# GpSimd's second bias addition behind its wait, and waits on VectorE's router steps in every round

### Which function is being tuned?

```python
# x: (16, 64, 112, 112)
x = x + conv_gate(_ln_c(x))      # norm over channels; channel max and mean -> 3x3 conv -> sigmoid scale
t = tokens(x)                    # one token of 64 channels per pixel
n = _ln_t(t)                     # norm over the 64 channels again
p = softmax(n @ router_w + router_b)            # 8 experts
top_p, top_i = top_k(p, 2); top_p /= sum(top_p)
y = einsum("bnd,edc->bnec", n, expert_w) + expert_b
t = t + einsum("bnk,bnkc->bnc", top_p, y[top_i])   # the two chosen experts of each token
```

### What does the change do?

It does two things. GpSimd's `logits_biased(r, 1)` of step 7 leaves `router` for a new function `router_late`, which the body calls after the second `vector_place` of the step (place 15 there) and before the units of the next step. And `vector_place` now waits at the odd places of `HALF_END` (13 to 27) in the rounds 2 to 7 too; at even places it still waits in round 8 alone. Round 1 has a body of its own without such waits. No operation is added or taken away.

```diff
@@ vector_place
             if r <= PAIRS and place in ROOT_END:
                 b_done(eng, r, B_DVE, ROOT_END[place])
-            if r == PAIRS and place in HALF_END:
+            if place in HALF_END and (r == PAIRS or place % 2 == 1) and r <= PAIRS:
                 b_done(eng, r, B_DVE, HALF_END[place])
@@ router (GpSimd)
                 elif step == 6:
                     logits_scaled(r, 1)
-                elif step == 7:
-                    logits_biased(r, 1)
                 elif step == 9:
...
+            def router_late(r, step):
+
+                if step == 7:
+                    logits_biased(r, 1)
+
@@ early_body
                     router(r, step)
+                    router_late(r, step)
@@ body
                     if ahead:
                         vector_place(pool, r, 2 * step + 1)
                     if tail:
                         router_tail(r - 1, step)
+                    if Bp:
+                        router_late(r, step)
                     if ahead:
                         scale_unit(r, v + 1, 0)
                         scale_x(r, v + 1)
```

### What does the profiler show before the change?

How to read it: one execution, slowest core, us unless ns; L and a number is a source line. 1 busy time by engine, 2 the same in 40 slices (tenths; PEclk the granted TensorE clock), 3 DMA queues, 4 the chain that set the end, 5 groups by cost and what they waited for, 6 DMA issues and landing times.

```text
span 1414.0 us, 33097 instructions
## 1 busy us (share of the span) xinstructions
PE 1310.5 (93%) x11750; PEld 620.3 (44%) x11750; DVE 1267.5 (90%) x1527; ACT 1052.3 (74%) x3950; POOL 1055.1 (75%) x643
## 2 busy tenths in 40 slices
PE   8865989999899998999899998999989998999998
PEld 8864434444344443444344443444434333333332
DVE  6787899989999899998989899998999988998887
ACT  5678878888799897988888887998879644444442
POOL 6335686778678786777958777787867779787985
PEclk9955999999999999999999999999999999999999
DMA  6442556767567675576666666676756556656774
GB/s 223 131 139 58 167 172 197 211 189 213 171 184 222 187 212 177 171 234 193 188 194 198 197 202 184 190 211 195 205 171 187 158 163 169 186 161 186 206 207 145
DMA packets 85845, 259.97 MB, mean 184 GB/s; under 512 B 13744, under 2 KB 13744, under 8 KB 85680
## 3 DMA queue, kind: packets, MB, share of 16 engines
q1 hardware_dynamic: 85680, 257.85, 61.3%
HBM read 206.42 MB, written 51.38 MB: 182 GB/s over the span
## 4 chain that ended last, share of the span: by engine, by line
PE 67%; DVE 14%; issue 8%; ACT 2%; POOL 0%; DVEq 0%; ACTq 0%; POOLq 0%
PE moe L571 40%; PE tm L496 10%; PE gb L517 9%; DVE gx L717 8%; PE tm L556 2%; PE tm L510 2%; PE moe L565 2%; PE tm L595 1%; DVE stats L694 1%; DVE ge L739 1%; DVE u L842 1%; DVE ot L730 1%; ACT sq L1004 1%; DVE oh L764 1%; DVE early_s L694 1%
## 5 line engine op out<-in xcount | busy, mean ns | idle before, releaser
L571 PE MATMUL moe<-gx,wc 128*64 128x448 f32 x3584 | 814.1, 558 | 0.0
L717 DVE TENSOR_TENSOR gx<-gb,xd 128x896 f32<-128x896 f32 x672 | 710.4, 1085 | 80.1 <-PE gb L517 73.3
L1249 POOL TENSOR_TENSOR gx<-gs,xd 128x896 f32<-128x896 f32 x224 | 469.6, 2096 | 231.9 <-ACT gs L1042 207.3
L1004 ACT ACTIVATE sq<-xct 112x64 f32<-112x64 f32 x1400 | 338.3, 245 | 8.5 <-DVE early_s L704 2.1
L1042 ACT ACTIVATE gs<-gb 128x896 f32<-128x896 f32 x224 | 205.2, 916 | 185.4 <-PE gb L517 179.2
L571 PEld LDWEIGHTS moe<-gx,wc 128*64 128x64 f32 x3584 | 222.6, 137 | 207.6 <-issue 165.3
L1004 ACT ACTIVATION_READ_ACCUMULATOR sq<-xct 112x1 f32 x1400 | 265.3, 190 | 0.0
L1266 POOL TENSOR_TENSOR tt<-xc,a1s 128x896 f32<-128x896 f32 x112 | 237.4, 2120 | 6.2 <-issue 4.5
L517 PE MATMUL gb<-s,cg 32*128 32x448 f16 x1792 | 177.5, 363 | 64.7 <-DVE gx L717 62.8
L517 PEld LDWEIGHTS gb<-s,cg 32*128 32x128 f16 x1792 | 48.1, 91 | 395.8 <-DVE gx L717 357.2
L496 PE MATMUL tm<-rhs,xa 64*112 64x74 f32 x2800 | 190.0, 278 | 10.6 <-ACT logit_mean L989 5.4
(11 more groups left out here) (95 smaller groups left out, 1119.5 us busy)
## 6 DMA issues: line engine op xcount, KB each, us to landing
xd<-in_x_dram SPq DMA_DIRECT2D x448, 224.0 KB, 4.0
xa<-in_x_dram SPq DMA_DIRECT2D x112, 448.0 KB, 4.3
xc<-in_x_dram SPq DMA_DIRECT2D x112, 448.0 KB, 4.5
out_dram<-ot SPq DMA_DIRECT2D x112, 448.0 KB, 3.4
gx<-in_const_g_dram SPq DMA_DIRECT2D x1, 384.0 KB, 5.4
cf<-in_const_f_dram SPq DMA_DIRECT2D x1, 333.5 KB, 2.8
cf<-in_L_ffn_expert_b_dram SPq DMA_DIRECT2D x12, 1.0 KB
gx<-in_L_ffn_expert_w_dram SPq DMA_DIRECT2D x1, 128.0 KB, 5.2
```

The costliest lines, as they stand in the source:

```text
L571: last = pe.matmul(moe[b * CH:(b + 1) * CH, c, 0:HALF], wc[:, k * CH:(k + 1) * CH], gx[:, u, b, :], start=False, stop=(k == KT - 1), skip_ ...
L717: dve.tensor_tensor(gx[:, i, :, :], gb[:, 2 * slot:2 * slot + 2, 0:HALF], xd[:, v % 2, :, c * HALF:(c + 1) * HALF], ALU.mult).then_inc(sca ...
L1004: last = act.activation(sq[:, n, :], xct[:, step % 2, n, :], ACT.Square, accum_out=to[:, 1, lo + n:lo + n + 1])
L1249: pool.tensor_tensor(gx[:, ND + j, :, :], gs[:, j, :, :], xd[:, v % 2, :, j * HALF:(j + 1) * HALF], ALU.mult).then_inc(scaled_p, 1)
```

### How long did it take before?

| | before |
|---|---|
| median of 3 runs | 1416.53 us |
| the profiled execution | 1415.82 us |
| span of its profile | 1414.0 us |
| PE busy | 1310.5 us (93%) |
| DVE (VectorE) busy | 1267.5 us (90%) |
| POOL (GpSimd) busy | 1055.1 us (75%) |
| ACT (ScalarE) busy | 1052.3 us (74%) |
| DMA | 259.97 MB, mean 184 GB/s |
| chain that ended last | PE 67%, DVE 14%, issue 8%, ACT 2% |

### Did it help?

New time over old: 0.9731, so faster.

The changed kernel takes 1378.83 us, the median of 4 runs (1377.95 to 1379.29); the kernel before took 1416.84 us beside it. The ratio is 0.9731, with a 95% interval of 0.9714 to 0.9748: 38 us, or 2.7%, less. The span of the profile fell from 1414.0 to 1377.5 us.

What follows compares the result with a forecast made beforehand. TensorE was taken to set the pace in steady rounds, about 11 us a step, VectorE nearly as full. Gaining 7.3 of 8.36 us per round, six times, 44 us, gave 1373 us, range 1366 to 1386 us.

Steps and rivals of the forecast that it cites:

- The main cause, which was predicted: Step 7, rounds 2 to 7: VectorE's one-hot (place 15) takes 6.41 us, held off while GpSimd works without a pause.
- the hold ended with GpSimd's third operation: Step 7: the one-hot ends when GpSimd's third operation in a row ends, at 703.11 + 2.08; shortest such one-hot 0.61 us.
- the loss was more than the hold: Places 14 to 18: 8.36 us lost, 5.8 in the one-hot and about 2.5 of disorder; TensorE waits 4.99 us.
- the later run of GpSimd would be absorbed: Steps 7 and 8: GpSimd waits some 0.9 us, ends near 706.1, delay absorbed; 7.3 us per round gained, six times 44.
- the other odd waits cost nothing: Other odd places: VectorE is done before ScalarE's copy lets GpSimd start, within 0.2 us, so waits there cost nothing.

### Why was the prediction right in its direction and size, and where it missed?

**The main cause, which was predicted: VectorE's one-hot in step 7 no longer stands behind a gapless run of GpSimd.** In the kernel before, GpSimd's bias addition started 0.23 us ahead of it, and a scaled unit (`gx`) and the `tt` product followed without a pause; the one-hot (`oh`, place 15) took 6.41 us in each of the six rounds 2 to 7 and 0.61 us after the change. VectorE's busy time fell by 26.5 us with the same operations: 5.8 us less in six one-hots, and 1.35 us more in six `dl`. The time fell by 38 us, from 1416.84 to 1378.83. With only the wait for place 15 kept of all the new waits (and the addition behind it), the kernel took 1378.37 us; with the waits and the addition left in its old place 1378.09 us; with the addition moved and no new wait 1415.51 us, its one-hots still at 6.41 us. So the gain comes from the waits (from that of place 15 alone, with the addition behind it), and the move adds nothing to the time.

**That the hold ended with GpSimd's third operation because that was the end of its run: right, but not as a rule.** The one-hot ended 0.48 us behind the end of that operation. With a pause of GpSimd right behind the addition the one-hot took 2.34 us and ended 0.49 us into the pause. But with the addition swapped ahead of the `parts` copy, and no wait at all, the one-hot got in between the two, took 1.36 us, and the kernel took 1374.98 us, less than the changed one. The Trainium skill, page SBUF — State Buffer, section "Who interferes with whom", says that a VectorE instruction with two inputs in SBUF contends with a GpSimd instruction that reads SBUF; its section "Summary: rules for kernel authors" says that the second of the two to issue is blocked until the first finishes. The trace agrees on who meets whom: the one-hot, `ge`, `key` and `dl`, each with two inputs in SBUF, are the ones held (6.41, 1.74, 0.90 and 2.43 us, against 0.61, 1.08, 0.61 and 1.08 alone). The 6.41 us over three operations go beyond one instruction of blocking, and there the measurement decides.

**That TensorE waited for it, and that the loss was more than the hold: right.** TensorE's 4.99 us of waiting are gone. Behind them the kernel before ran part of the next 11 us at 1.2 GHz (granted clock 0.69 in the mean), with 3.25 us for eight expert matmuls that take 1.72 us at 2.4 GHz; after the change the granted clock is 1.00 there. The two steps between places 14 and 18 took 30.18 us before and 23.43 us after.

**That the later run of GpSimd would be absorbed, so that 7.3 us per round come back: this is the step that was off.** The prediction took the loss per round as 8.36 us, by which the two steps with the held one-hot are longer than the next two (21.82 us), and kept 7.3 of it. It held that GpSimd's three operations, moved behind the one-hot, meet only VectorE's work that does not mind them. They meet `dl`, the operation of place 16: it starts 0.62 us into the `tt` product and takes 2.43 us instead of 1.08, and GpSimd's next unit is drawn out to 2.94 us. Before the change `dl` came when GpSimd was idle, so the slow step had hidden this collision. The term measured 6.4 us per round (38.3 us in six) where 7.3 (44 us) was forecast. Two parts make up the difference. The loss was read from one round, 30.18 us for the two steps, and the mean of the six is 29.82: 0.36 us per round. And after the change 1.6 us over the 21.82 are left, where 1.06 was allowed: 0.55 us per round. With the `tt` product made to wait for `dl` too, `dl` takes 1.08 us again, the two steps take 22.4 us, 1.0 us less in each round, and the kernel 1371.94 us, 6.9 us less than the changed kernel and 1 us from the forecast 1373. So the collision with `dl` is 1.0 of the 1.6 us that are left; what the other 0.6 us are is not shown. A row of the trace before had the warning, in round 8, where the same product meets the same operation:

```profile
1198.41 2.08 POOL L1266 TENSOR_TENSOR tt<-xc,a1s 128x896 f32<-128x896 f32 x1
1198.72 2.72 DVE L769 SCALAR_TENSOR_TENSOR dl<-oh,lg 112x896 f32<-112x896 bf16 x1
```

**That the other odd waits cost nothing: right.** Without those seven the time is 1378.37 us against 1378.83. The prediction had VectorE done at most 0.2 us behind ScalarE's copy. GpSimd stops longer than that at one of them: 2.90 us for VectorE's `gap` in step 8, against 2.51 us for ScalarE's `gs` where the wait is left out. No cost of that shows in the time.

### What carries over to other kernels?

Look for operations whose longest duration is ten times their shortest, and lay the other engines' timelines beside the long ones: here one operation of 0.6 us, held for 6.4 us in six rounds, cost 2.7% of a kernel whose engines all looked busy. A short pause of the blocking engine gave most of the time back here, and so did a swap of two of its operations. Before counting the full gain, shift the blocker's later work by the new wait and look at which operation of the same kind it meets next; places where the two already meet elsewhere in the trace have the price, as the 2.72 us of `dl` in round 8 did here. And read the loss in every round before multiplying that of one: here one round read 30.18 us and the mean was 29.82.

### What did the runs show of the hardware?

- Which boundary between two GpSimd operations lets a held VectorE operation in is not settled. The one-hot missed two boundaries and ended only behind GpSimd's last operation; with the addition swapped ahead of the copy it got in at the first; and `ge`, started at 189.88 and 189.89 us in two kernels, got in at the first in one (1.74 us) and missed four in the other (8.71 us), with GpSimd 0.15 us later. No phase within GpSimd's operation that I could read off separates all cases. One thing holds in all eight traces: a one-hot, `key`, `ge` or `dl` that met GpSimd either got in at the first boundary, or, in 18 cases (12 one-hots, 6 `ge`), missed two or four and got in only where GpSimd paused, never in between. Wherever it got in, VectorE's operation ended about 0.5 us (bf16 inputs) or 0.95 us (a float32 input) behind the end of one of GpSimd's.
- The hold goes both ways: when VectorE gets in, the GpSimd operation behind it is drawn out, here `parts` from 1.0 to 1.42 us and `gx` from 2.1 to 2.94 us.
- The reductions of the router do not take part. In the changed kernel `key_max` runs wholly within GpSimd's `tt` product and takes 1.09 us, where all 32 of that kernel take 1.07 to 1.09, and the page SBUF — State Buffer of the Trainium skill, section "Who interferes with whom", has it that a tensor_reduce never contends on this chip:

```profile
675.90 2.48 POOL L1266 TENSOR_TENSOR tt<-xc,a1s 128x896 f32<-128x896 f32 x1
...
676.46 1.09 DVE L736 TENSOR_REDUCE key_max<-key 112x112 bf16<-112x896 bf16 x1
```

- With two small subtractions (0.27 us each) and a spare tile added ahead of the one-hot, the kernel was 0.6% slower (1425.6 us): in five of six rounds the hold had gone from place 15 to place 13 and was longer, 8.7 us instead of 6.4. Whether the moved tiles or the shift of 0.15 us in GpSimd's timing did it is not shown. Small edits to such a pair of engines can't be judged by their own cost.
